# Early stages of a conv-attention and slot-FFN block rebuilt: convolution read from PSUM, tokens transposed back from channels, column-tiled last layer of the bias network, GpSimd work in pieces

## The chip, the cores and the metric

The kernel runs on the 8 cores of one Trainium2 chip, two images of the batch of 16 on each core, with no exchange between cores. The metric is the device time in microseconds of the slowest core.

## What is computed

Two blocks with residuals. For each image of 256 channels by 16x16 pixels:

```
x   = x + conv(ln_c(x))            # deformable attention in 4 patches of 8x8 pixels
t   = tokens(x)                    # 256 tokens of 256 channels
out = t + ffn(ln_t(t))             # soft mixture of slots

conv: xn      = layernorm over channels, * ln_g + ln_b
      q       = grouped 1x1 projection of xn (8 groups, 16 channels each)
      offsets = tanh(W2 gelu(depthwise 6x6 conv, stride 4, of q)) * 4     # 4 keys per patch
      kv      = bilinear samples of xn at grid + offsets; k, v = projections of kv
      bias    = W3 relu(W2 relu(W1 sign(pos) log1p|pos| + b1) + b2) + b3  # hidden width 64
      out     = out_w (softmax(q k * scale + bias) v) + out_b
ffn:  xn      = rms_norm(t) * gamma_x;  se = rms_norm(slot_embeds) * gamma_slot   # 1024 slots
      logits  = xn se^T;  dispatch = softmax over tokens;  combine = softmax over slots
      out     = combine (gelu((dispatch^T xn) W1) W2)
```

pos runs over every pair of a query (64 per patch) and a key (4 per patch), for 8 groups: the bias network is evaluated at 256 x 4 x 8 points per image.

## The kernel before, in words

Everything is written by hand: each engine (TensorE = PE, VectorE = DVE, ScalarE = ACT, GpSimd = POOL, SyncE = SP) has its own list of calls at the end of its function, works through it strictly in order, and waits on semaphores. Work of one engine can therefore be held up by whatever stands before it in its list.

**Stages.** (1) `norm`: statistics of the token tiles, `rstd` by a power on POOL, the normalized tokens `xn_tok`; PE transposes them (L1272), ACT applies gain and offset per channel into `xn_ch` (L952). (2) `queries`: two half-width matmuls (L1281, each writes 64 of the 128 PSUM partitions), ACT copies the result to `q` (L940), and `offset_conv` on DVE multiplies `q` by the taps (L522) and sums (L528). (3) ACT: gelu (L962); PE: offsets by group (L1289, for the bias network) and for every pixel (L1297, for the sampling); ACT tanh; DVE and ACT make the positions `pos_in` (L549 to L592) and the sampling weights `w_samp`. Beside this DVE applies `ln_g` and `ln_b` to the tokens in two passes over 128x1024 (L504, L510), because the samples are taken from tokens. (4) The bias network, in 16 chunks of 512 columns: `layer1` (L1354, one matmul in the fp32r format; L1349 and L1350 in the first chunks), relu `bias_h1` on ACT (L997), `layer2` (L1368 adds the bias b2 as a 32-row matmul, L1371 is four matmuls with the hidden activations as weights, 128 columns each), then relu and the product with w3 (either one op on DVE, L621, or ACT L1003 followed by POOL L339), and `bias_sum` on DVE (L630) adds up 64 hidden channels. Between the chunks stand the samples (L1308), keys and values (L1319, L1322), scores (L1331), the transposes of the slot embeddings (L1508, after DVE has scaled them, L609), and for image 0 the attention output (L1380, L1385, L1393), its residual, the second norm and the transposes `prep_channels` (L1402). (5) From `logit(0, 0)` on (L1255, `split_product`: each product is three fp32r matmuls of high and low parts), the slot FFN of both images; the attention of image 1 ends in between. Its lists are the same in both kernels, apart from the pieces named below.

**Numbers of passes.** A matmul of plain fp32 operands shows as two passes in the trace (x8 for four matmuls), one of fp32r as one.

**Filling.** `keep_clock(n)` (L1266) issues n matmuls on a blank tile whose result nobody reads.

**PSUM.** Banks 0 to 3 belong to the queries and the bias network, two buffers per layer; banks 4 to 7 are a ring, used in the order of the table `RING_USES`: a step takes the next bank and waits until the use four places earlier has been read.

**DMA.** All loads are issued by SP in one order: image 0, the first small operands (which hold the identity and the query weights), image 1, the others, the slot embeddings, the weights.

Of the kernel before, what the change touches and what calls it, by code (L numbers as in the profile page):

```python
# [27 lines left out]
P = 128  # L28
# [42 lines left out]
def _columns(widths):  # L71
# [13 lines left out]
    ("cpb_w1", PAIRS * P), ("mask_head", GROUPS), ("off_w2_all", 2 * P), ("cpb_b1", 1), ("cpb_w2", P), ("cpb_b2", P)]  # L85
_FOR_SAMPLES = [
    ("ln_g", DIM), ("ln_b", DIM), ("grid", 2 * PJG), ("pixel", 2), ("mask_window", 2), ("mask_half", 2 * GROUPS),
    ("cpb_w3", P), ("wk", 2 * P), ("wv", 2 * P), ("cpb_b3", 1)]
# [4 lines left out]
WIDTH = _columns(_FOR_QUERIES + _FOR_BIAS + _FOR_SAMPLES + _FOR_REST)  # L93
# [8 lines left out]
def moments(dve, n, stats_ready, sums_ready, mv_ready, stats, sums, mv):  # L102

    dve.wait_ge(sums_ready[0], sums_ready[1])
    wait(dve, mv_ready, 3 * n)
    dve.tensor_tensor(sums[:, :, 0:2], stats[:, :, 1:3], stats[:, :, 4:6], ALU.add).then_inc(stats_ready, 1)
    dve.tensor_tensor(sums[:, :, 2], stats[:, :, 1], stats[:, :, 4], ALU.subtract).then_inc(stats_ready, 1)
    dve.wait_ge(stats_ready, 2 * n + 2)
    dve.tensor_scalar(mv[:, :, 0], sums[:, :, 0], 0.5, None, ALU.mult).then_inc(mv_ready, 1)
    dve.scalar_tensor_tensor(mv[:, :, 2], sums[:, :, 2], 0.25, sums[:, :, 2], ALU.mult, ALU.mult)\  # L110
        .then_inc(mv_ready, 1)
    dve.wait_ge(mv_ready, 3 * n + 2)
    dve.scalar_tensor_tensor(mv[:, :, 1], sums[:, :, 1], 1.0 / DIM, mv[:, :, 2], ALU.mult, ALU.add)\
        .then_inc(mv_ready, 1)

# [30 lines left out]
def program(nc, x, small, w1, w2, slot_embeds, out):  # L149

    TERMS = ((0, 0), (1, 0), (0, 1))
    with ExitStack() as scope:
# [10 lines left out]
        cols = sb("small_operands", [P, WIDTH])  # L163
# [19 lines left out]
        p_stats, p_sums, p_mv = sb("p_stats", [P, TILES, 6]), sb("p_sums", [P, TILES, 3]), sb("p_mv", [P, TILES, 3])  # L183
        p_guard, p_var, p_rn = (sb(n, [P, TILES]) for n in ("p_guard", "p_var", "p_rn"))
# [16 lines left out]
        se_square = h_f[:].rearrange("p i (e d) -> p (i e) d", d=DIM)  # L201
# [98 lines left out]
        with nc.Block() as block:  # L300
# [20 lines left out]
            def _(pool):  # L321
# [1417 lines left out]
```

## Time and profile before

| | |
|---|---|
| median of 3 runs | 211.77 us (211.09 to 212.22) |
| time of the profiled execution | 211.3 us |
| its span, slowest core (core 2) | 209.5 us; cores 206.9 to 209.5 us |
| mean granted TensorE clock, by core | 0.967 to 0.992; core 2: 0.967 |
| busy: PE / DVE / ACT / POOL | 194.2 / 118.0 / 95.1 / 80.6 us |
| bytes moved | 6.48 MB, nearly all before 22 us |
| first `layer2` matmul starts | 28.09 us |
| `logit(0, 0)` starts | 67.17 us |
| `up(0, 0)` starts | 81.56 us |

The span is counted from the first instruction of the core to its last; 1.8 us of the execution's time lie around it. All times below are on this axis.

### The profile page before, as it was taken

To read this page: it belongs to the slowest core of one execution; us is meant where nothing else is said; L and a number is where in the kernel's file an instruction comes from. 1 tells how busy PE (TensorE), PEld (TensorE's weight loads), DVE (VectorE), ACT (ScalarE), POOL (GpSimd) and SP (SyncE) were. 2 spreads that over 40 slices of the span, in tenths; PEclk is the share of its full clock that TensorE was granted. 3 is DMA by queue.
4 is the path that set the end of the run, shared out by engine and by line. 5 is a ranking of instruction groups with operands and counts; after the bars stand their busy time and mean duration, and the time that the engine had idled before them with its cause. 6 is when DMAs were issued, how large, how long until landed. Compare 5 with 4: busy or idle time off the path is not lost.

```text
span 209.5 us, 3124 instructions; the slowest of 8 cores (206.9 to 209.5 us)
## 1 busy us (share of the span) xinstructions
PE 194.2 (93%) x1165; PEld 162.9 (78%) x1165; DVE 118.0 (56%) x233; ACT 95.1 (45%) x189; POOL 80.6 (38%) x79
## 2 busy tenths in 40 slices
PE   7256999999999999989999999999999999999994
PEld 5133678677677886879889887889899888999994
DVE  2449862889989799657714627909661212222251
ACT  2041777655465379752332517597630331312240
POOL 2196229947246100442742404004170333444400
PEclk9958599999999999999999999999999999999999
DMA  5997000051000000000000000000001000000001
GB/s 120 274 270 218 20 0 3 0 150 55 0 0 0 0 3 0 0 2 3 2 0 3 2 0 0 3 0 0 0 3 50 0 3 0 0 0 3 0 0 50
DMA packets 4062, 6.48 MB, mean 31 GB/s; under 512 B 208, under 2 KB 3408, under 8 KB 4048
## 3 DMA queue, kind: packets, MB, share of 16 engines
q1 hardware_dynamic: 4048, 6.29, 10.8%
q8 instruction: 9, 0.15, 0.3%
q14 instruction: 5, 0.04, 0.1%
HBM read 5.76 MB, written 0.52 MB: 30 GB/s over the span
## 4 chain that ended last, share of the span: by engine, by line
PE 77%; DVE 9%; DMA 3%; ACT 3%; POOL 3%; issue 2%; SPq 0%; ACTq 0%; DVEq 0%; POOLq 0%
PE bank L1255 58%; PE bank L1371 4%; DMA xs<-x 3%; PE bank L1455 2%; PE bank L1446 2%; PE bank L1368 2%; PE bank L1266 2%; DVE h L522 1%; DVE xn_tok L489 1%; PE bank L1436 1%; DVE xn_f L698 1%; POOL disp_hi L347 1%; PE bank L1297 1%; PE bank L1354 1%; DVE bias L630 1%
## 5 line engine op out<-in xcount | busy, mean ns | idle before, releaser
L357 POOL TENSOR_TENSOR hidden_lo<-h_f,hidden_hi 128x512 fp32r<-128x512 f32 x32 | 41.5, 1298 | 80.8 <-DVE hidden_hi L777 80.8
L777 DVE CAST hidden_hi<-h_f 128x512 fp32r<-128x512 f32 x32 | 21.5, 674 | 48.4 <-ACT h_f L1086 48.2
L1086 ACT ACTIVATE h_f<-bank,col_rec 128x512 f32<-128x512 f32 x32 | 21.8, 689 | 53.0 <-PE bank L1255 51.4
L1255 PE MATMUL bank<-comb_hi,hidden_hi 128*128 128x256 f32 x128 | 36.9, 288 | 0.7 <-issue 0.7
L1255 PE MATMUL bank<-comb_lo,hidden_hi 128*128 128x256 f32 x128 | 36.2, 283 | 0.0
L1255 PE MATMUL bank<-comb_hi,hidden_lo 128*128 128x256 f32 x128 | 36.2, 283 | 0.0
L1255 PE MATMUL bank<-z_hi,disp_hi 128*128 128x512 f32 x64 | 25.8, 403 | 0.3 <-issue 0.3
L1255 PEld LDWEIGHTS bank<-comb_hi,hidden_hi 128*128 128x128 f32 x128 | 24.4, 191 | 1.1 <-POOL hidden_lo L357 0.9
L1255 PE MATMUL bank<-z_hi,disp_lo 128*128 128x512 f32 x64 | 25.2, 393 | 0.0
L1255 PE MATMUL bank<-z_lo,disp_hi 128*128 128x512 f32 x64 | 25.2, 393 | 0.0
L1255 PEld LDWEIGHTS bank<-comb_hi,hidden_lo 128*128 128x128 f32 x128 | 24.5, 191 | 0.2
L1255 PEld LDWEIGHTS bank<-comb_lo,hidden_hi 128*128 128x128 f32 x128 | 24.5, 191 | 0.0
L1371 PE MATMUL bank<-small_operands,h 128*128 128x128 f32 x128 | 18.5, 288 | 0.0
L1371 PEld LDWEIGHTS bank<-small_operands,h 128*128 128x128 f32 x128 | 15.5, 191 | 3.9 <-issue 3.9
L339 POOL TENSOR_TENSOR h<-h,small_operands 128x512 f32<-128x512 f32 x11 | 12.0, 1101 | 10.3 <-ACT h L1003 10.3
L1266 PE MATMUL bank<-blank 128*128 128x512 f32 x33 | 13.2, 552 | 1.5 <-POOL blank L427 1.5
L1255 PEld LDWEIGHTS bank<-z_hi,disp_hi 128*128 128x128 f32 x64 | 12.0, 188 | 3.1 <-issue 0.7
L1255 PEld LDWEIGHTS bank<-z_lo,disp_hi 128*128 128x128 f32 x64 | 12.0, 187 | 2.8
L1255 PEld LDWEIGHTS bank<-z_hi,disp_lo 128*128 128x128 f32 x64 | 12.1, 188 | 2.1
L630 DVE TENSOR_REDUCE bias<-h 128x8 f32<-128x512 f32 x16 | 10.3, 675 | 4.7 <-POOL h L339 4.7
L997 ACT ACTIVATE h<-bank,small_operands 128x512 f32<-128x512 f32 x16 | 11.0, 684 | 3.1 <-PE bank L1350 1.9
L1266 PEld LDWEIGHTS bank<-blank 128*128 128x128 f32 x33 | 8.6, 273 | 4.1 <-POOL blank L427 1.5
(175 smaller groups left out, 374.6 us busy)
## 6 DMA issues: line engine op xcount, KB each, us to landing
w_in<-w SPq DMA_DIRECT2D x2, 1024.0 KB, 11.8
logits<-slot_embeds SPq DMA_DIRECT2D x1, 1024.0 KB, 17.0
small_operands<-small SPq DMA_DIRECT2D x1, 842.5 KB, 11.1
small_operands<-small SPq DMA_DIRECT2D x1, 602.5 KB, 9.0
xs<-x SPq DMA_DIRECT2D x2, 256.0 KB, 4.9
out<-xs SPq DMA_DIRECT2D x4, 128.0 KB, 1.7
small_operands<-small SPq DMA_DIRECT2D x1, 385.0 KB, 17.5
small_operands<-small SPq DMA_DIRECT2D x1, 212.5 KB, 4.5
```

The lines of the kernel that those rows point to most:

```text
L339: pool.tensor_tensor(buf, buf, col("cpb_w3").unsqueeze(1).broadcast_to([P, KEYS, P]), ALU.mult)\
L357: pool.tensor_tensor(lo, h_f[:, i % 2], hi.bitcast(F32), ALU.subtract).then_inc(g.h_lo_ready, 1)
L630: dve.tensor_reduce(bias[:, TILES * m + t, :, 2 * pair:2 * pair + 2], h2[:, n % H2_BUFS].rearrange("p (j i m) -> p j i m", j=KEYS, i=2), a ...
L777: dve.tensor_copy(h_p[s % 2][0][:, fh * BANK:(fh + 1) * BANK], h_f[:, i % 2]).then_inc(g.h_hi_ready, 1)
L997: act.activation(h1[:, n % 2], ps_pre[n % 2], ACT.Relu, bias=col("cpb_b1")).then_inc(g.h1_ready, 1)
L1086: act.activation(h_f[:, i % 2], ring_bank("up", p, i)[:], ACT.Gelu, scale=col_rec[:, p, i // 2:i // 2 + 1])\
L1255: last = pe.matmul(ps, stationary[u], moving[v], start=first and i == 0 and j == 0, stop=final and i == len(steps) - 1 and j == len(TERMS) ...
L1266: pe.matmul((ring[RING_BANKS - 1] if bank is None else bank)[:], blank[:, 0:P], blank[:], start=True, stop=True)
L1368: pe.matmul(ps.rearrange("p (j m) -> p j m", m=P), b2_sum[:], b2_rows[:].unsqueeze(1).broadcast_to([BLOCK, KEYS, P]), start=True, stop=False)
L1371: last = pe.matmul(ps[:, tile(j)], h1[:, n % 2, tile(j)], col("cpb_w2"), start=False, stop=j == KEYS - 1)
L1446: last = pe.transpose(ps[:, tile(e)], dispT[:, 4 * half + e, tile(t)], ident)
L1455: last = pe.transpose(ps[:, e * TOK + t * P:e * TOK + (t + 1) * P], logits[:, t, tile(2 * k + e)], ident)
```

## The change

**Loads.** The first small operands are now loaded through ACT's DMA queue, and so are two columns of 128 values (b2 and w3, one value per partition, 4 bytes each). The blocks on SP's queue no longer hold `ln_g`, `ln_b` and the broadcast b2 and w3.

**Norm.** `bn_aggr`, once per tile, takes the place of the five small ops of `moments` (and, in the second norm, of two more).

**Convolution.** `offset_conv` reads the queries in PSUM; the copy to `q` comes later on ACT. PE transposes `xn_ch` back into tokens (`tokens`, L1259 of the new kernel) and ACT copies them out; the two DVE passes of `ln_g` and `ln_b` are gone. `keep_clock` goes from 6, 4, 4, 2 and 7 matmuls to 4, 2, 3, 1 and none.

**Bias network.** `layer2` has the weights stationary and one matmul of 512 columns; b2 is added in the relu. The product with w3 is now on PE: `layer3` writes four pairs of groups of one token tile to one bank, each matmul with 32 weight columns to its own 32 partitions; ACT copies the bank, PE transposes it (`bias_by_token`), and DVE adds two numbers per key and pair to the scores. The chunks now run over the pairs of one token tile, then the next tile. Of the 16 relus of layer 2 DVE does 14, ACT two. POOL has none of this work any more.

**POOL.** It scales the slot embeddings (DVE did), splits `w1` in four pieces, adds `out_b` in two (of 128x512, for image 1 only after the first four `hidden_low`), and the splitting of `cpb_w1` is partly on ACT.

**Late pieces.** `layer3(3)` and `bias_by_token(3)` stand between the logits of image 0.

```diff
 def offset_conv(m):
-    dve.wait_ge(g.q_ready, m + 1)
+    dve.wait_ge(g.q_ps_ready, m + 1)
-    qv = q[:].rearrange("p (n y x) -> p n y x", n=IMAGES * PATCHES, y=WIN)[:, part]
+    qv = ps_q[m][:, 0:TOK].rearrange("p (n y x) -> p n y x", n=PATCHES, y=WIN)
...
+def tokens(m):                                   # PE
+    pe.wait_ge(g.xn_ch_ready, HALVES * m + HALVES)
+    ps = take_bank(pe, "tokens", m)
+    for t in range(TILES):
+        for h in range(HALVES):
+            last = pe.transpose(ps[:, t * DIM + h * P:t * DIM + (h + 1) * P],
+                                xn_ch[:, m, h * TOK + t * P:h * TOK + (t + 1) * P], ident)
+    last.then_inc(g.tokens_ps_ready, 1)
...
 def layer2(n):
-    pe.matmul(ps.rearrange("p (j m) -> p j m", m=P), b2_sum[:],
-              b2_rows[:].unsqueeze(1).broadcast_to([BLOCK, KEYS, P]), start=True, stop=False)
-    for j in range(KEYS):
-        last = pe.matmul(ps[:, tile(j)], h1[:, n % 2, tile(j)], col("cpb_w2"), start=False, stop=j == KEYS - 1)
-    last.then_inc(g.h2_ps_ready, 1)
+    pe.matmul(ps, col("cpb_w2"), h1[:, n % 2], start=True, stop=True).then_inc(g.h2_ps_ready, 1)
+
+def layer3(t):
+    done = sum(i not in H2_ON_ACT for i in range(PAIRS * t + PAIRS))
+    pe.wait_ge(g.h2_dve_ready, done)
+    wait(pe, g.h2_act_ready, PAIRS * t + PAIRS - done)
...
+    ps = take_bank(pe, "last", 0, t)
+    for pair in range(PAIRS):
+        last = pe.matmul(ps[pair * BLOCK:(pair + 1) * BLOCK], w3_pair[:], h2[:, (PAIRS * t + pair) % H2_BUFS],
+                         start=True, stop=True)
+    last.then_inc(g.last_ready, 1)
+
+def bias_by_token(t):
+    pe.wait_ge(g.bias_rows_ready, t + 1)
+    ps = take_bank(pe, "lastT", 0, t)
+    for key in range(KEYS):
+        last = pe.transpose(ps[:, tile(key)], bias_rows[t % 2][:, tile(key)], ident)
+    last.then_inc(g.bias_ready, 1)
...
-def bias_relu_weigh(n):                          # DVE
+def bias_h2(n):
     dve.wait_ge(g.h2_ps_ready, n + 1)
+    dve.wait_ge(g.columns_got, 32)
...
+    dve.tensor_scalar(h2[:, n % H2_BUFS], ps_h2[n % 2], b2_col[:], 0.0, ALU.add, ALU.max).then_inc(g.h2_dve_ready, 1)
...
-    dve.tensor_reduce(bias[:, TILES * m + t, :, 2 * pair:2 * pair + 2],
-                      h2[:, n % H2_BUFS].rearrange("p (j i m) -> p j i m", j=KEYS, i=2), axis=AX_X, op=ALU.add)\
+def bias_sum(t):
+    dve.wait_ge(g.sim_ready, 1)
+    dve.wait_ge(g.bias_ready, t + 1)
+    by_pair = sim[:, t].rearrange("p k (a i) -> p k a i", i=2)
+    rows = ring_bank("lastT", 0, t).rearrange("p (k a r) -> p k a r", k=KEYS, a=PAIRS)
+    dve.tensor_tensor(by_pair, by_pair, rows[:, :, :, 0:2], ALU.add).then_inc(g.sum_ready, 1)
...
+def slot_embeds_scale(half):                     # POOL
+    pool.wait_ge(g.se_sc_done, half + 1)
+    for e in range(4 * half, 4 * half + 4):
+        pool.tensor_scalar(se_n[:, e], se_n[:, e], se_sc[:, e:e + 1], None, ALU.mult).then_inc(g.se_n_done, 1)
...
 # ACT's list
+    act.dma_start(cols[:, 0:FOR_QUERIES], small[:, 0:FOR_QUERIES]).then_inc(g.early, 16)
+    for column, name in ((b2_col, "cpb_b2"), (w3_col, "cpb_w3")):
+        lo, hi = COLS[name]
+        act.dma_start(column[:], small[0:1, lo:hi].rearrange("o p -> p o")).then_inc(g.columns_got, 16)
```

The order moves on two engines at the places that matter below. **PE, from the second chunk on, before** (L1368 and L1371 are layer2, L1354 is layer1, L1308 the samples, L1319 and L1322 keys and values):

```order
L1368 MATMUL bank<-b_rows,b_sum 128x512
L1371 MATMUL bank<-small_operands,h 128x128 x4
L1354 MATMUL bank<-disp_hi,cpb_w 128x512
L1308 MATMUL bank<-w_samp,xn_tok 128x64 x8
L1368 MATMUL bank<-b_rows,b_sum 128x512
L1371 MATMUL bank<-small_operands,h 128x128 x4
L1354 MATMUL bank<-disp_hi,cpb_w 128x512
L1368 MATMUL bank<-b_rows,b_sum 128x512
L1371 MATMUL bank<-small_operands,h 128x128 x4
L1354 MATMUL bank<-disp_hi,cpb_w 128x512
L1319 MATMUL bank<-kv_m,small_operands 64x256 x2
L1322 MATMUL bank<-small_operands,kv_m 128x128 x4
```

and **PE at the same place now**, from the fifth chunk on (L1344 is layer2, L1333 layer1, L1286 the samples, L1355 the four column tiles of layer3, L1297 and L1300 keys and values, L1364 the transposes of `bias_by_token`):

```order
L1344 MATMUL bank<-h,small_operands 128x512
L1333 MATMUL bank<-disp_hi,cpb_w 128x512
L1286 MATMUL bank<-w_samp,xn_tok 128x64 x8
L1344 MATMUL bank<-h,small_operands 128x512
L1333 MATMUL bank<-disp_hi,cpb_w 128x512
L1355 MATMUL bank<-h,w_pair 32x512 x4
L1297 MATMUL bank<-kv_m,small_operands 64x256 x2
L1300 MATMUL bank<-small_operands,kv_m 128x128 x4
L1344 MATMUL bank<-h,small_operands 128x512
L1333 MATMUL bank<-disp_hi,cpb_w 128x512
L1364 MATMUL bank<-small_operands,h_f 128x128 x4
```

The samples moved from after the second chunk to after the fifth, and each fourth chunk is followed by layer3 and, one step later, by four transposes.

**POOL in the bias stage, before** (L347 positions, L402 to L408 norms of the slot embeddings, L339 the product with w3, L421 the low part of w1):

```order
L347 TENSOR_TENSOR disp_hi<-pos_in 128x512 x2
L402 TENSOR_SCALAR se_sm<-se_ss 128x4
L405 TENSOR_TENSOR se_rn<-se_sm,minus_half 128x4
L408 TENSOR_SCALAR se_sc<-se_rn 128x4
L347 TENSOR_TENSOR disp_hi<-pos_in 128x512 x2
L339 TENSOR_TENSOR h<-h,small_operands 128x512
L421 TENSOR_TENSOR w_lo<-w_in,w_hi 128x1024
L339 TENSOR_TENSOR h<-h,small_operands 128x512
```

and **now** (L325 positions, L371 the scaling, L379 `out_b`, L386 the low part of w1, L318 the power of the second norm):

```order
L325 TENSOR_TENSOR disp_hi<-pos_in 128x512 x4
L358 TENSOR_SCALAR se_sm<-se_ss 128x4
L361 TENSOR_TENSOR se_rn<-se_sm,minus_half 128x4
L364 TENSOR_SCALAR se_sc<-se_rn 128x4
L371 TENSOR_SCALAR logits<-logits,se_sc 128x256 x4
L358 TENSOR_SCALAR se_sm<-se_ss 128x4
L361 TENSOR_TENSOR se_rn<-se_sm,minus_half 128x4
L364 TENSOR_SCALAR se_sc<-se_rn 128x4
L371 TENSOR_SCALAR logits<-logits,se_sc 128x256 x4
L379 TENSOR_TENSOR xs<-xs,small_operands 128x512
L386 TENSOR_TENSOR w_lo<-w_in,w_hi 128x512 x2
L318 TENSOR_TENSOR p_rn<-p_var,minus_half 128x2
```

POOL's eleven products with w3 are gone, and the eight scalings of the slot embeddings stand there in one run; the third and fourth position tile wait for `w_samp`, and the second pair of `w1_low` waits until image 0 is normalized.

## Rows read from the trace of the kernel before

**Rows 1.** The page: busy time of PE, and granted clock in 40 slices of 5.24 us.

```profile
PE 194.2 (93%) x1165; PEld 162.9 (78%) x1165; DVE 118.0 (56%) x233; ACT 95.1 (45%) x189; POOL 80.6 (38%) x79
...
PEclk9958599999999999999999999999999999999999
```

**Rows 2.** The chain that ended last, in order of time: start us, us, what.

```profile
1.72 6.50 DMA xs<-x
...
8.99 0.64 DVE xn_tok L489 x2
...
10.51 0.71 POOL rstd L326
11.25 2.14 DVE xn_tok L489 x2
...
15.22 0.39 ACT q L940
15.64 2.04 DVE h L522 x4
...
18.28 0.79 DVE h L522 x4
19.09 0.58 DVE conv_sum L528
...
20.16 0.54 PE bank L1289 x2
...
24.74 1.71 PE bank L1266 x4
...
52.84 1.60 PE bank L1266 x7
...
67.17 4.47 PE bank L1255 x18
...
81.56 4.47 PE bank L1255 x18
```

**Rows 3.** A stretch of PE: length, busy (count), granted clock, DMA share, GB/s.

```profile
20.00:21.00 1.00, 0.84 (x3) 0.63 0.33 133
```

**Rows 4.** Timeline of PE: start us, us, line, shapes, passes.

```profile
28.09 0.49 PE L1368 MATMUL bank<-b_rows,b_sum 32*128 32x512 f32 x1
28.51 1.16 PE L1371 MATMUL bank<-small_operands,h 128*128 128x128 f32 x8
29.42 0.48 PE L1354 MATMUL bank<-disp_hi,cpb_w 128*128 128x512 f32 x1
29.83 0.50 PE L1368 MATMUL bank<-b_rows,b_sum 32*128 32x512 f32 x1
...
37.38 0.65 PE L1319 MATMUL bank<-kv_m,small_operands 128*64 128x256 f32 x4 [0.51 <-DVE kv_m L601]
...
41.46 1.16 PE L1371 MATMUL bank<-small_operands,h 128*128 128x128 f32 x8
42.55 0.66 PE L1331 MATMUL bank<-k_bd,q 128*64 128x32 f32 x16
...
46.55 0.60 PE L1508 MATMUL bank<-small_operands,logits 128*128 128x128 f32 x4
...
57.63 1.03 PE L1393 MATMUL bank<-small_operands,q 128*128 128x256 f32 x4
```

**Rows 5.** Timeline of POOL.

```profile
17.65 0.61 POOL L391 TENSOR_SCALAR b_low<-b_low,small_operands 32x128 f32<-32x128 f32 x1
...
31.36 1.04 POOL L405 TENSOR_TENSOR se_rn<-se_sm,minus_half 128x4 f32<-128x4 f32 x1
```

**Rows 6.** Timeline of DVE.

```profile
37.84 0.68 DVE L621 SCALAR_TENSOR_TENSOR h<-bank,small_operands 128x512 f32<-128x512 f32 x1
...
70.89 0.21 DVE L639 TENSOR_TENSOR sim<-sim,bias 128x64 f32<-128x64 f32 x1
...
72.12 0.69 DVE L722 TENSOR_REDUCE col_max<-bank 128x2 f32<-128x512 f32 x1 [0.46 <-PE bank L1436]
```

More of the change, by code:

```diff
@@ L479, in variance @@
                         part = slice(TILES * m, TILES * m + TILES)
-                        moments(dve, m, g.sums_ready, (g.stats_ready, TILES * m + TILES), g.mv_ready,
-                                stats[:, part], sums[:, part], mv[:, part])
-                        dve.wait_ge(g.mv_ready, 3 * m + 3)
+                        for t in range(TILES * m, TILES * m + TILES):
+                            dve.wait_ge(g.stats_ready, t + 1)
+                            dve.bn_aggr(mv[:, t], stats[:, t]).then_inc(g.mv_ready, 1)
+                        dve.wait_ge(g.mv_ready, TILES * m + TILES)
                         dve.tensor_scalar(vv[:, part], mv[:, part, 1], 1.0 + LN_EPS, LN_EPS * LN_EPS, ALU.mult, ALU.add)\
@@ L958, in queries, with bias_weights @@
                     copy(q[:, m * TOK:(m + 1) * TOK], ps_q[m][:, 0:TOK]).then_inc(g.q_ready, 1)
+                def tokens(m):
+                    act.wait_ge(g.tokens_ps_ready, m + 1)
+                    copy(xn_tok[:, TILES * m:TILES * m + TILES].rearrange("p t d -> p (t d)"), ring_bank("tokens", m)[:])\
+                        .then_inc(g.xn_tok_ready, 1)
+                def bias_weights():
+                    w = col("cpb_w1")
+                    act.wait_ge(g.for_bias, 16)
+                    act.wait_ge(g.cpb_w1_sign_done, 1)
+                    copy(cpb_w1[:], w, scale=sign[:]).then_inc(g.cpb_w1_hi_done, 1)
+                    act.wait_ge(g.cpb_w1_hi_done, 1)
+                    copy(w, w, scale=col("mask_part")[:, 1:2]).then_inc(g.cpb_w1_mask_done, 1)
                 def offset_gelu():
@@ L1119, in _ @@
                 normed(1)
+                bias_weights()
+                tokens(0)
+                offset_gelu()
                 queries(0)
-                queries(1)
-                offset_gelu()
                 offset_tanh_by_group()
@@ L1125, in _ @@
                 position_log()
+                queries(1)
                 load_table(ACT.Tanh, 2)
@@ L1342, in layer1 @@
                         pe.wait_ge(g.h1_ready, n - 1)
-                    w, i = cpb_w1[:, tile(pair)], TILES * m + t
-                    if n < TILES:
+                    w = cpb_w1[:, tile(pair)]
+                    if n < 2:
                         shape = [P, PJT, WIN, WIN]
@@ L1374, in probabilitiesT, with chunk @@
+                def bias_by_token(t):
[4 more added lines that the diff above has]
+                    last.then_inc(g.bias_ready, 1)
+                def chunk(n):
+                    layer2(n)
+                    if n + 2 < ALL_CHUNKS:
+                        layer1(n + 2)
                 def probabilitiesT(m):
+                    pe.wait_ge(g.attn_ready, 4 * m + 4)
@@ L1572, in _ @@
                 logitT(0, 1)
+                bias_by_token(3)
                 logit(0, 3)
```

443 lines of the change are left out of this document (189 added, 254 removed).

## The prediction

> **What bounds it now.** I read four things. First the page: PE is busy for 93% of the span [rows 1], so what counts is PE's list and the holes in it. Then the chain in order of time [rows 2]. Up to the first layer2 it runs over a load, DVE, POOL, ACT and hardly over PE; from 28.09 us on it is nearly all PE. So there are three stretches. Front: up to the first layer2 at 28.09, bound by latencies. Chunks: 28.09 to `logit(0, 0)` at 67.17, 39.1 us, bound by PE's list with some waits. Rest: from 67.17, bound by PE, and the same list after `up(0, 0)` at 81.56 [rows 2, 4]. Third the clock: the page shows it at half (1.2 GHz) for most of the third and the fifth slice (10.5 to 15.7, 21 to 26), the second time from just after 20, and nearly full in the sixth, up to 31 [rows 1, 3]; I take it as back at 27. PE stood nearly idle before both falls. Last PE's own timeline, which gives a slot (start to next start) for each step [rows 4].
>
> **Front (A).** I follow the chain [rows 2] and move each step.
> - Image 1's load is issued one place (some 0.5 us) earlier, as the small operands leave SP's queue. It took 6.50 us, with all queues full. The two column loads (256 packets of 4 bytes) come in between; the trace has no such load. I take 0.4 us gained, between 0.5 gained and 0.5 lost (one issue slot either way).
> - `bn_aggr` for `moments`: the five ops lie between the end of the first `xn_tok` pair at 9.63 and `rstd` at 10.51, 0.9 us with what follows. Two ops without a chain of waits: 0.4 gained, between 0 and 0.6 (the trace has no bn_aggr).
> - The second pair of `xn_tok` takes 2.14 us against 0.64 for the same work of image 0, while POOL splits cpb_w1. POOL's list now has only a sign there, and the rest waits for ACT, which comes to it later: 1.5 gained.
> - Conv(0) starts at 15.64, after ACT's copy of 0.39; read from PSUM it saves that copy. It starts at 15.64 - 0.4 - 0.4 - 1.5 - 0.4 = 12.9.
> - The chain then waits for conv(1). Its queries now stand behind `tokens(0)` on PE: q(0) at 12.9, four transposes at half clock 0.9, queries 1.1, so q(1) at 14.9. Conv(1) is 0.79 + 0.58, with something for PSUM 1.5: done at 16.4, gelu as before. Before, this point was 19.67. So 3.2 gained. The conv of image 0 (2.04, also slowed) no longer matters.
> - On PE `tokens(1)` and four `keep_clock` (0.43 each at half clock: 1.71 for four) now end at about 17.2, later than the gelu. The offset matmul goes from 20.16 to about 17.2: 3.0 gained. ACT's copies of cpb_w1 and `tokens(0)` end before the gelu is due and cost nothing; if the conv were 2 us quicker they would be next.
> - Before `layer1(0)` stand three `keep_clock` (before four): 0.4. The first layer2 starts at 24.8: **A = -3.3**, between -4.4 (full clock here) and -1.5 (load and bn_aggr at their bad ends, PSUM reads no quicker).
>
> **Chunks (B).** Slots before [rows 4]: L1368 28.09 to 28.51 = 0.42, L1371 to 29.42 = 0.91, layer1 to 29.83 = 0.41.
> - New layer2: two passes over 512 columns. Four passes over 256 took 0.88 to 1.0 (L1393, 57.63), so 0.22 a pass, 0.43 for 512: 0.87 us, say 0.89. Against 0.42 + 0.91 = 1.33 that is 0.44 less, x16 = -7.0.
> - layer3: four matmuls of 32 weight columns and 512 data columns. Two 64-column halves over 256 columns (L1319, four passes) took 0.65 where four full-width passes took 1.03 [rows 4]: the halves run side by side. I take the same for four quarters: two passes of 0.43, and 0.19 before them, 1.05 us. Ends: 0.87 and 3.5 (side by side without loss; one after the other). I take the low one because it is the form nearest to L1319. Three stand in this stretch: +3.2.
> - `bias_by_token`: four transposes, 0.53 each with its start (L1508's four passes show as 0.60 with their tail [rows 4]); three: +1.6.
> - `keep_clock(7)` goes: -1.6 [rows 2]. What it filled is the wait for the attention of image 0; by my table DVE has it ready at 48.2 while PE arrives at 48.2, so nothing comes back.
> - The waits go from 1.5 us to about 0.5: `kv_m`'s 0.51 [rows 4] and others go, since DVE loses sixteen sums and eight scalings.
> - The clock: the chunks now begin at 24.8. If the clock falls at 20 as before [rows 3] and is back at 27, the first 2 us go at half speed: +0.95 (0 if it does not fall).
> - Sum: -7.0 + 3.2 + 1.6 - 1.6 - 1.0 + 0.95 = -3.9, and -0.3 since fewer slots wait for a weight load: **B = -4.2**; `logit(0, 0)` at 67.2 - 3.3 - 4.2 = 59.7.
>
> Cover: each chunk takes PE 1.28; DVE's relu takes 0.68 (L621, the same read from PSUM) [rows 6]. ACT has its relu and some 0.6 of other work per chunk, which is close; it is what would bound next. POOL: after the sampling weights (30.4) two position tiles 2.4, norms 1.7 (1.04 of it the power), then eight scalings. A scaling with one value per partition over 128 columns took 0.61 [rows 5]; over 256 I take 1.15, between 0.6 and 1.5. Done at 45.7, wanted by PE at about 48.7: 3.0 us of slack.
>
> The Trainium skill ("TensorEngine Tiling (Array Packing)", Key Properties) says that changing the tiling mode drains TensorE, which speaks against layer3: it adds eight changes. The row agrees that there is a price, and it is small: L1371's eight passes start at 41.46 and take 0.91, and the half-width L1331 starts at 42.55, 0.18 later [rows 4]. That is the 0.19 above. The same page gives up to 4x for 32 columns (Theoretical Speedup), by which layer3 is at its low end; no row here shows more than two tiles side by side.
>
> **Rest (C).** `layer3(3)` 1.05 and `bias_by_token(3)` 0.53 are on PE's path. DVE takes `col_max` of image 0 only after `bias_sum(3)` and the softmax of image 1 (from 70.89 to 0.46 before 72.12, 0.8 us [rows 6]). Before, `col_max` came 4.95 after `logit(0, 0)` (67.17 to 72.12). Now: four logits less one 4.2, layer3 1.05, two logitT 0.9, four transposes 0.55, sum and softmax 1.0 = 7.7. DVE works without a gap from `col_max` to what `up(0, 0)` waits for, so the delay of 2.7 goes through: **C = +2.7**, between 1.6 (PE's two steps alone) and 3.5. POOL's `biased(1)` (1.2 us) falls in a hole of 6 us after the first four `hidden_low`; it costs nothing. After `up(0, 0)` the lists are the same.
>
> **Sum.** -3.3 - 4.2 + 2.7 = -4.8. Against the profiled execution's 211.3 that is **206.5 us**; that execution is 0.5 below the median of the three (211.77), and from there the sum would give 207.0. A change within 0.5% (1.1 us) is about what a measurement cannot tell from none.
>
> **Rivals.**
> 1. *The four column tiles run one after the other.* Each layer3 is 8 passes of 0.43, 3.5 instead of 1.05: +2.45, four times 9.8, all on PE: 216.3, slower. It decides from 2.25 us per layer3. Against it: the halves of L1319 start together. For it: no four tiles in the trace. 5%. If only two run at once, 1.75: +2.8, 209.3. 8%.
> 2. *The clock does not fall in the front.* Cores 0 and 1 have a higher mean clock over the span than core 2 (0.984 and 0.992 against 0.967), and with the shorter idle gaps of PE it could hold everywhere: 0.95 in B and about 1.1 in A: 204.4. Against it: the filling is thinner, 10 instead of 23 blanks. 20%.
> 3. *POOL becomes the bound.* If a scaling takes 2.0 us, the last is ready at 52.5 instead of 48.7: 3.8 lost, 210.3, no change. It decides from 1.5. 7%. The Trainium skill ("SBUF — State Buffer", SBUF: two separate sides) has DVE and GpSimd share one port pair under an exclusive lock. The row for it is the 2.14 against 0.64 [rows 2]: by that rule POOL's long run of scalings would block DVE in ops that read SBUF on both sides. DVE's work in that stretch reads PSUM, and L621 kept its 0.68 beside POOL's w1_low at 37.84 [rows 6], so I charge nothing.
> 4. *The gain of the front is not real*: the load of image 1 is late behind the column loads or the clock falls later and longer: A only -1.5, 208.3. 5%.
>
> **Chances.** Forecast 55%, rival 1 in its two forms 5 and 8, 2: 20, 3: 7, 4: 5. Faster by over 0.5% (under 210.7): all but the serial tiles and POOL, with a little taken off for waits that I miss: 0.86. Same 0.08 (POOL). Slower 0.06. The range goes from 203.0 (the clock holds, and A and B at their good ends) to 210.0; it leaves out the serial tiles and most of POOL.
>
> **What would show it.** In the new profile: first layer2 near 24.8; the second `xn_tok` pair at 0.7; layer2 plus layer1 at 1.28 a chunk; L1355 at about 1.05 per four matmuls, with four starts at nearly the same time; `logit(0, 0)` near 59.7 and `up(0, 0)` near 76.8; POOL's L371 near 1.15 each. I am wrong if L1355's four spread over more than 2 us, if PE waits for the slot embeddings (L1504) or for ACT's relu (L951) between chunks, or if the gap from `logit(0, 0)` to `up(0, 0)` grows by more than 3.5.

## The result, and the profile after

| | before | after |
|---|---|---|
| median | 211.43 us (210.53 to 212.22, 4 runs) | 203.5 us (202.58 to 203.77, 4 runs) |
| ratio | | 0.963, 95% interval 0.9599 to 0.966 |
| span of the profiled execution, core 2 | 209.5 us | 200.8 us |
| first `layer2` starts, core 2 | 28.09 | 24.47 |
| `logit(0, 0)` starts, core 2 | 67.17 | 55.69 |
| `up(0, 0)` starts, core 2 | 81.56 | 72.83 |

The kernel is 7.9 us faster; the prediction said 206.5 us, 203.0 to 210.0. The slowest core of the profiled execution after (203.29 us) is core 3 with a span of 201.4 us; core 2 is given in the table because it is the core of the rows ahead of the prediction. Ratios are taken from the executions in which no die shows a lowered clock. By its three stretches the 8.7 us of core 2 are A = -3.6 (forecast -3.3), B = -7.9 (forecast -4.2) and C = +2.7 (forecast +2.7); from `up(0, 0)` on both need 128.0 us. So nearly the whole miss lies in the chunks. By the medians over the eight cores A is only -2.5 (first `layer2` at 26.59 before, 24.12 after), B -7.8 and C +2.8: core 2 was a bad core of the kernel before, as told below.

The page of the kernel after, busy times, granted clock of core 3 and the groups of layer2 and of DVE's relu (columns of a group: out<-in, count | busy, mean ns | idle before, what ended it); it answers to [rows 1, 6]:

```profile
PE 186.7 (93%) x1096; PEld 149.8 (74%) x1096; DVE 99.7 (49%) x204; ACT 94.9 (47%) x188; POOL 70.1 (35%) x72
...
PEclk9999999999999999999999999999999999999999
...
L1344 PE MATMUL bank<-h,small_operands 128*128 128x512 f32 x32 | 16.9, 610 | 0.1
...
L570 DVE TENSOR_SCALAR h<-bank,b_col 128x512 f32<-128x512 f32 x14 | 10.4, 750 | 6.6 <-PE bank L1344 5.1
```

PE is still busy 93% of a shorter span. DVE lost 18.3 us of work, POOL 10.5. The clock row holds a trap: four transposes in the front take 1.05 us on this core (15.02 to 16.07 in the chain below), as long as on core 2 at the granted clock 0.50 (14.32 to 15.37). They ran at half speed (1.2 GHz) though the row shows nines; cores 3 and 7 both show it so.

The chain that ended last, core 3, in order of time (start us, us, what), which answers to [rows 2]:

```profile
1.21 8.59 DMA xs<-x
9.82 0.75 DVE stats L435 x2
12.86 1.11 PE bank L1240 x4
13.97 1.05 PE bank L1249 x4
15.02 1.05 PE bank L1259 x4
16.07 1.08 PE bank L1249 x4
17.17 0.78 DVE h L468 x4
...
26.47 0.86 PE bank L1344 x2
27.55 0.86 PE bank L1344 x2
...
33.94 1.00 PE bank L1355 x8
```

The front still begins with the load of image 1, and it lands later than before, not earlier: on core 2 the statistics of image 1 start at 9.19, before at 8.24. From 12.86 on PE is on the chain: transposes, queries, tokens, queries, as the forecast said of conv(1). The first chunks then follow each other every 1.09 us.

Core 2, granted clock and busy times in stretches of the front (length; busy (count) of PE, PEld, DVE, ACT, POOL; clock; DMA share; GB/s), which answers to [rows 3]:

```profile
11.00:13.00 2.00, 1.26 (x7) 0.77 (x5) 0.73 (x2) 1.02 (x2) 0.90 (x2) 0.50 1.01 287
...
19.00:21.00 2.00, 0.57 (x3) 0.25 (x2) 1.70 (x6) 1.97 (x5) 0.00 (x0) 1.00 0.25 102
21.00:23.00 2.00, 1.58 (x7) 1.01 (x7) 1.81 (x5) 1.97 (x4) 0.04 (x1) 1.00 0.02 8
```

The first fall of the clock is still there, the second one (0.63 from 20 on before, [rows 3]) is gone, although PE is busy for only 0.57 of 2 us from 19 to 21. In the kernel before, six of the eight cores show a second fall and cores 4 and 6 do not; in the kernel after none does. The same stretch of the kernel before, core 2 and below it core 4:

```profile
21.00:23.00 2.00, 1.89 (x5) 1.00 (x4) 1.76 (x6) 1.97 (x4) 0.00 (x0) 0.50 0.10 43
```

```profile
21.00:23.00 2.00, 1.43 (x6) 1.25 (x7) 1.76 (x6) 1.96 (x5) 0.00 (x0) 1.00 0.04 16
```

PE's timeline on core 3, which answers to [rows 4]:

```profile
26.30 1.02 PE L1344 MATMUL bank<-h,small_operands 128*128 128x512 f32 x2
26.76 0.80 PE L1333 MATMUL bank<-disp_hi,cpb_w 128*128 128x512 f32 x1
27.39 1.02 PE L1344 MATMUL bank<-h,small_operands 128*128 128x512 f32 x2
...
33.87 1.06 PE L1355 MATMUL bank<-h,w_pair 128*32 128x512 f32 x8
34.86 0.65 PE L1297 MATMUL bank<-kv_m,small_operands 128*64 128x256 f32 x4
```

A chunk that follows another is 27.39 - 26.30 = 1.09 us, three passes of 512 columns with 0.23 for layer1's and 0.43 for each of layer2's, and nothing between them. A chunk next to another step takes up to 1.24. layer3 is 34.86 - 33.87 = 0.99 us for eight passes, 0.12 a pass where one of layer2's takes 0.43.

POOL and DVE on core 3, the scaling of the slot embeddings, and what stands between the transposes of layer3(3) and `col_max` (answers to [rows 5, 6]):

```profile
33.58 3.63 POOL L371 TENSOR_SCALAR logits<-logits,se_sc 128x256 f32<-128x256 f32 x4
```

```profile
63.73 0.19 DVE L578 TENSOR_TENSOR sim<-sim,bank 128x32 f32<-128x32 f32 x1 [3.28 <-PE bank L1364]
...
64.40 0.68 DVE L667 TENSOR_REDUCE col_max<-bank 128x2 f32<-128x512 f32 x1
```

Four scalings take 3.63, 0.91 each. `col_max` starts 8.06 after `logit(0, 0)` (56.34) where it started 4.95 after it before. DVE stood idle for 3.28 us ahead of it and then did the attention's sum first.

### The profile page after: what moved, and what is told of

Read it like the earlier page. It is cut to its first block, busy times and chain, and to the rows that moved or that the text cites. A ratio compares the mean times of both kernels' runs of the same rounds, so it can differ in the third digit from the quotient of the medians.

```text
span 201.4 us, 2978 instructions; the slowest of 8 cores (199.5 to 201.4 us)
## 1 busy us (share of the span) xinstructions
PE 186.7 (93%) x1096; PEld 149.8 (74%) x1096; DVE 99.7 (49%) x204; ACT 94.9 (47%) x188; POOL 70.1 (35%) x72
## 4 chain that ended last, share of the span: by engine, by line
PE 83%; DVE 6%; DMA 4%; ACT 3%; issue 2%; POOL 0%; SPq 0%; DVEq 0%; ACTq 0%
PE bank L1223 59%; PE bank L1344 7%; DMA xs<-x 4%; PE bank L1355 2%; PE bank L1442 2%; PE bank L1451 2%; PE bank L1432 1%; PE bank L1333 1%; PE bank L1249 1%; PE bank L1389 1%; DVE col_max L667 1%; PE bank L1504 1%; PE bank L1286 1%; ACT dispT L1010 1%; PE bank L1364 1%
## 5 line engine op out<-in xcount | busy, mean ns | idle before, releaser
L1344 PE MATMUL bank<-h,small_operands 128*128 128x512 f32 x32 | 16.9, 610 | 0.1
L570 DVE TENSOR_SCALAR h<-bank,b_col 128x512 f32<-128x512 f32 x14 | 10.4, 750 | 6.6 <-PE bank L1344 5.1
L1333 PE MATMUL bank<-disp_hi,cpb_w 128*128 128x512 f32 x14 | 11.2, 797 | 0.0
L1010 ACT ACTIVATE dispT<-bank,col_neg 128x256 f32<-128x256 f32 x16 | 7.4, 475 | 4.8 <-DVE col_neg L670 4.8
L1234 PE MATMUL bank<-blank 128*128 128x512 f32 x20 | 8.0, 538 | 1.5 <-POOL blank L392 1.5
L1223 PE MATMUL bank<-w_hi,slot_embT_hi 128*128 128x256 f32 x32 | 9.1, 285 | 0.0
## 6 DMA issues: line engine op xcount, KB each, us to landing
out<-xs SPq DMA_DIRECT2D x4, 128.0 KB, 1.7
```

Of the source, the lines that this page charges most:

```text
L570: dve.tensor_scalar(h2[:, n % H2_BUFS], ps_h2[n % 2], b2_col[:], 0.0, ALU.add, ALU.max).then_inc(g.h2_dve_ready, 1)
L1010: act.activation(dispT[:, slot], ring_bank("logitT", p, k)[:, e * TOK:(e + 1) * TOK], ACT.Exp, bias=col_neg[:, slot:slot + 1], accum_out=c ...
L1223: last = pe.matmul(ps, stationary[u], moving[v], start=first and i == 0 and j == 0, stop=final and i == len(steps) - 1 and j == len(TERMS) ...
L1234: pe.matmul((ring[RING_BANKS - 1] if bank is None else bank)[:], blank[:, 0:P], blank[:], start=True, stop=True)
L1333: pe.matmul(ps_pre[n % 2], w, pos_all[:, i], start=True, stop=True).then_inc(g.pre1_ready, 1)
L1344: pe.matmul(ps, col("cpb_w2"), h1[:, n % 2], start=True, stop=True).then_inc(g.h2_ps_ready, 1)
```

## Experiments

All were run beside the kernel before on the same chip; ratios are to it, with the 95% interval. In us against the kernel after means the difference of the two ratios times 211.4. Marks are medians over the eight cores of one profiled execution, since a core's mark moves by 1 us with its load: image 0 there (first statistics) 7.07 after and 3.80 before; image 1 there 8.54 and 7.66; gelu 17.42 and 18.88; first layer1 22.67 and 24.96; `logit(0, 0)` 55.37 and 65.64; `col_max` 63.42 and 70.57. The arrival of image 1 also differs from run to run: in the nine kernels with the loads of after its median is between 8.19 and 9.20.

### The chunk: is it the mode of TensorE? zero128, zero32

The chunk was 1.09 and not 1.28, and before its slot was 1.74 where its passes explain less. Both kernels add to each layer2 a product of zeros, once with 128 rows and once with 32 rows, the form of L1368 of the kernel before. They add nothing to the result. The edit, abridged:

```diff
-pe.matmul(ps, col("cpb_w2"), h1[:, n % 2], start=True, stop=True)
+pe.matmul(ps, blank[0:R, 0:P], blank[0:R, :], start=True, stop=False)   # R = 128 or 32
+pe.matmul(ps, col("cpb_w2"), h1[:, n % 2], start=False, stop=True)
```

> The changed kernel, with one more matmul ahead of each layer2: a blank of 128 rows added into the same bank (it adds zero), in all 16 chunks. Theory M (what the old layer2 lost beside its passes was the change of tiling mode around its 32-row bias matmul; a step in the same mode hides its weight load): each costs one pass, 0.23 us, 16 x 0.23 = 3.7, so about 207.2 us, and L1333 to the blank shows no gap. Rival W (any further step exposes a weight load of 0.18): 16 x 0.42 = 6.7, 210.2 us.

> The same blank, but of 32 rows, as the old bias matmul had. Theory M: the mode changes twice per chunk and 0.18 us is exposed each time, 0.23 + 0.36 = 0.6 per chunk, 9.5 in all, about 213.0 us, 6 us more than with 128 rows. Rival W: the rows do not matter, the same time as with 128 rows.

Measured: zero128 205.42 us, 0.9728 (0.9694 to 0.9761), +2.1 against after. zero32 211.01 us, 0.9993 (0.9975 to 1.0012), +7.7. The same 16 products of zeros cost 5.6 us more with 32 rows than with 128. PE's weight loads of zero128, core 1, and below it those of zero32, core 2 (timeline of PEld: start us, us, line, shape, then idle time before):

```profile
26.62 0.19 PEld L1344 LDWEIGHTS bank<-blank 128*128 128x128 f32 x1 [0.24 <-issue]
26.85 0.42 PEld L1345 LDWEIGHTS bank<-h,small_operands 128*128 128x128 f32 x2
27.52 0.19 PEld L1333 LDWEIGHTS bank<-disp_hi,cpb_w 128*128 128x128 f32 x1 [0.24 <-issue]
```

```profile
26.75 0.18 PEld L1344 LDWEIGHTS bank<-blank 32*128 32x128 f32 x1 [0.56 <-issue]
27.18 0.30 PEld L1345 LDWEIGHTS bank<-h,small_operands 128*128 128x128 f32 x2 [0.24 <-issue]
27.71 0.19 PEld L1333 LDWEIGHTS bank<-disp_hi,cpb_w 128*128 128x128 f32 x1 [0.24 <-ACT h L951]
28.46 0.18 PEld L1344 LDWEIGHTS bank<-blank 32*128 32x128 f32 x1 [0.56 <-issue]
```

And the matmuls of the same stretches, zero128, then zero32:

```profile
26.85 0.40 PE L1344 MATMUL bank<-blank 128*128 128x512 f32 x1
27.09 1.02 PE L1345 MATMUL bank<-h,small_operands 128*128 128x512 f32 x2
```

```profile
26.75 0.50 PE L1344 MATMUL bank<-blank 32*128 32x512 f32 x1
27.18 1.12 PE L1345 MATMUL bank<-h,small_operands 128*128 128x512 f32 x2
27.74 0.79 PE L1333 MATMUL bank<-disp_hi,cpb_w 128*128 128x512 f32 x1
28.46 0.50 PE L1344 MATMUL bank<-blank 32*128 32x512 f32 x1
```

With 128 rows the weight load of the zeros (26.62) runs 0.23 before its matmul (26.85), under the pass ahead. With 32 rows load and matmul start together at 26.75 and 28.46, and the full-height load behind it (27.18) starts with its matmul as well: the 0.18 to 0.19 of a load stand open twice in a chunk. The chunk takes 28.46 - 26.75 = 1.71 against 1.33. Sixteen times 0.38 is 6.1 us, and 5.6 were measured. The sign needs care: layer1's load (27.52 and 27.71) also starts within 0.03 us of its matmul, in both kernels, and nothing is lost there; the proof is the step of the chunk against the sum of its passes. So it is shown that a 32-row product among full-height ones costs two exposed weight loads, about 0.19 us each. That the cause is the change of tiling mode, and not the 32 rows themselves, is argued from the full-height load behind it, which is exposed as well. The kernel before paid it twice a chunk for its bias of 32 rows: its steps of 0.42 and 0.41 [rows 4] are a pass of 0.23 and a load of 0.19. The Trainium skill ("TensorEngine Tiling (Array Packing)", Key Properties) says that a change of mode drains TensorE, and I had cited it against layer3. These rows agree with it, but it speaks for this change: it adds 8 changes and takes 32 away.

zero128 expected more of the whole than came: 16 passes of 0.23 are 3.7 us, 2.1 arrived in the time and 2.5 in the stretch from layer1 to `logit(0, 0)`. By PE's starts the steps of layer1, layer2 and the zeros do take 3.7 us more; 0.56 us of waits between the chunks are gone, and other steps behind them (transposes, the output projection) take 0.6 less.

### The mode alone, in the kernel before: before_rows128

The edit, abridged (POOL also zeroes the two tiles first):

```diff
-b2_rows, b2_sum = at("b2_rows", [BLOCK, P], F32R), at("b2_sum", [BLOCK, P], F32R)
+b2_rows, b2_sum = at("b2_rows", [P, P], F32R), at("b2_sum", [P, P], F32R)   # zero below row 32
```

> The kernel before, with one thing changed: the tiles of the b2 matmul (L1368) have 128 rows, zero below the 32, so that it no longer changes TensorE's tiling mode. Theory M: each of the 16 chunks loses 0.36 to 0.38 us of exposed weight loads, up to 5.8 us, less what then turns into waits for ACT, DVE and POOL (POOL's product with w3 takes 1.09 and DVE's sum 0.68 per chunk): 2 to 5 us faster than before. Rival: the gain of the new layer2 came from its fewer passes and not from the mode: no change.

Measured: 211.42 us, 1.0002 (0.998 to 1.0025): my expectation missed. The mechanism is in the trace. PE, core 2 of this kernel:

```profile
43.48 0.47 PE L1371 MATMUL bank<-b_rows,b_sum 128*128 128x512 f32 x1 [0.19 <-DVE h L624]
43.78 1.05 PE L1374 MATMUL bank<-small_operands,h 128*128 128x128 f32 x8
...
44.91 0.60 PE L1511 MATMUL bank<-small_operands,logits 128*128 128x128 f32 x4
```

The step from bias to transposes is 44.91 - 43.48 = 1.43, where before it was 0.43 + 0.91 + 0.32 = 1.66 in the same place (44.89 to 46.55), and from 29 to 67 us PE is busy 32.6 instead of 36.7 us. But the stretch got faster by 1.1 us only (`logit(0, 0)` at 64.56 by the median). The stretch from 40 to 50 us, first in this kernel, then in the kernel before, core 2 (PE, PEld, DVE, ACT, POOL, clock, DMA, GB/s):

```profile
40.00:50.00 10.00, 9.81 (x85) 8.89 (x84) 9.80 (x16) 6.58 (x15) 7.26 (x8) 1.00 0.34 107
```

```profile
40.00:50.00 10.00, 10.00 (x74) 7.52 (x73) 8.85 (x18) 5.82 (x13) 5.93 (x7) 1.00 0.35 106
```

DVE goes from 8.85 to 9.80 of 10 us and becomes the bound; keys and values now wait 1.59 us for DVE's `kv_m`, where they waited 0.51 [rows 4]. From the first layer2 to `logit(0, 0)` PE's steps alone sum to 32.4 us, 37.6 before, and its waits to 5.5, 1.4 before; on core 2 all but 0.5 of them end with DVE. So about 5 us of PE time were bought, and 1.1 came out at `logit(0, 0)`. In the kernel after DVE is busy 16.8 of the 26.7 us from 28.9 to 55.6, so there PE's saving can count. The remaining 1.1 us is lost on the slowest core, which sets the time. In the eleven executions behind the ratio the span of the median core is 207.25 us (median of the executions), 208.1 before, and that of the slowest 209.4, 209.3 before. In the profiled one seven of eight spans are 205.3 to 207.5 us. On core 3 (209.6) PE is busy 0.46 of the 2 us from 52 to 54, its granted clock is 0.71 in the next 2 us and 0.50 in the 2 after, and it takes 1.3 us longer than the median core from layer2 to `logit(0, 0)`. The other ten executions have no trace, so for them the clock is not shown.

### Do the four column tiles run at once? l3full

The edit, abridged (the weights of each pair stand in a 128-column tile of their own, zero elsewhere):

```diff
-last = pe.matmul(ps[pair * BLOCK:(pair + 1) * BLOCK], w3_pair[:], h2[...], start=True, stop=True)
+last = pe.matmul(ps[:], w3_pair[:, pair], h2[...], start=pair == 0, stop=pair == PAIRS - 1)
```

> layer3 without column tiles: the same weights stand in a 128-column tile that is zero elsewhere, and four full-width matmuls add into one bank. Theory: they run one after the other, 8 passes of 0.43 = 3.45 us instead of 1.0, four times 2.45 = 9.8 on PE's path, about 213.3 us. Rival: part of it is hidden by waits of PE for ACT or DVE in this stage, which are under 1 us in all, so at least +8.5.

Measured: 212.59 us, 1.0056 (1.0037 to 1.0076), +9.0 against after, and 0.6% above the kernel before. Its layer3 on core 1 (timeline of PE):

```profile
35.13 3.60 PE L1356 MATMUL bank<-h,w_pair 128*128 128x512 f32 x8
38.66 0.65 PE L1298 MATMUL bank<-kv_m,small_operands 128*64 128x256 f32 x4
```

3.53 instead of 0.99 us for the same eight passes of 512 columns. Three of these lie ahead of `logit(0, 0)` (+7.1 us in the marks), the fourth behind it (+2.3). The tiles run side by side, and without that the whole change would be worth nothing. That is rival 1, priced at 9.8 and measured at 9.0.

### Front: the loads. early_sp, cols_late_early_sp

```diff
+sp.dma_start(cols[:, 0:FOR_QUERIES], small[:, 0:FOR_QUERIES])      # between the images, both kernels
+sp.dma_start(column[:], ...)                                       # behind the small blocks, the second only
-act.dma_start(cols[:, 0:FOR_QUERIES], small[:, 0:FOR_QUERIES])     # both
-act.dma_start(column[:], ...)                                      # the second only
```

> The first small operands go back to SP's queue, between the two images; the two column loads stay on ACT's. Theory Q (the block on a second queue shares the DMA engines with image 0 and delays it): image 0 is there at 3.9 instead of 7.1 us, image 1 at about 8.0 instead of 8.5 (median of the cores), the first layer2 0.5 earlier, 203.0 us. Rival C (the 256 packets of 4 bytes of the columns are what delays the images): image 0 stays near 7, no change or, as image 1 is issued later, 0.4 slower.

> As early_sp, and the two column loads are issued by SP after the third block of small operands, behind everything that the front waits for. Theory C2 (the 4-byte packets share the DMA engines with image 1): image 1 is there at about 7.5 instead of 8.1 us (median of the cores), first layer1 0.5 earlier than in early_sp, 202.6 us. Rival: image 1 is bound by the bytes ahead of it; no change against early_sp, 203.1.

Measured: early_sp 203.13 us, 0.9632 (0.9592 to 0.9672), no difference in the time that could be told. Its marks move: image 0 at 3.98 (7.07 after), image 1 at 8.09 (8.54), layer1 at 21.98 (22.67). cols_late_early_sp 202.12 us, 0.96 (0.9577 to 0.9623): image 1 at 7.40, layer1 at 21.22, `logit(0, 0)` at 53.91, which is 1.5 before after's. So the small block on ACT's queue holds up image 0 by 3.1 us, which costs little, as the chain starts at image 1. By these medians it holds up image 1 by 0.45, and the columns by another 0.7. Neither step is shown by itself: 8.09 is only 0.1 below the lowest of the nine kernels with the loads of after (8.19 to 9.20), and `combined`, which has the loads of cols_late_early_sp, has image 1 at 7.86. Both changes together are clear (7.40 and 7.86). In the time, the interval of cols_late_early_sp still meets that of after; `combined` against colmax_first differs by these loads alone and shows 0.9 us, with intervals that don't meet. Of the 826 packets of core 2 from 4 to 9 us 311 are under 512 bytes after, 76 of 534 with the columns late. By these medians 256 packets of 4 bytes, 1 KB in all, hold up a load of 256 KB by 0.2 to 0.7 us (7.86 or 7.40 against 8.09). Whether by their number or by their queue was not told apart.

### Front: the port and the copy. pool_cpb, conv_copy

pool_cpb gives POOL the whole splitting of `cpb_w1` again, as before; conv_copy lets ACT copy the queries ahead of the convolution, as before (its copy of the tokens of image 0 then comes behind the gelu). The edits, abridged:

```diff
+pool.tensor_copy(cpb_w1[:], w); pool.tensor_tensor(w, w, cpb_w1, ALU.subtract)         # pool_cpb
+pool.tensor_tensor(w, w, in_low, ALU.mult); pool.tensor_tensor(cpb_w1[:], cpb_w1, in_high, ALU.mult)
-bias_weights()                                                                         # ACT
```

```diff
-dve.wait_ge(g.q_ps_ready, m + 1)                                                       # conv_copy
+dve.wait_ge(g.q_ready, m + 1)
```

> The changed kernel with POOL doing all the splitting of cpb_w1 again, right after the second rstd. Theory P (POOL's reads block DVE): the second pair of xn_tok takes 2.1 instead of 0.7 us and the first layer1 starts 1.4 later: about 204.8 us. Rival: POOL now gets its operands later than the xn_tok pair runs (for_bias lands later), so nothing is blocked: 203.4.

> The changed kernel with ACT's copy of the queries back ahead of the convolution, which reads SBUF again. Theory: the copy of image 1's queries is on the chain: 0.4 later from the gelu on, 203.9 us. Rival: no change, since PE's blanks end later than the gelu anyway.

Measured: pool_cpb 204.95 us, 0.9707 (0.9687 to 0.9728), +1.6. The two pairs of `xn_tok` on core 2 of pool_cpb, DVE:

```profile
10.11 0.72 DVE L454 TENSOR_SCALAR xn_tok<-xs,mv,rstd 128x256 f32<-128x256 f32 x2
...
12.00 2.02 DVE L454 TENSOR_SCALAR xn_tok<-xs,mv,rstd 128x256 f32<-128x256 f32 x2 [0.81 <-POOL rstd L311]
```

The second pair takes 2.02 instead of 0.73 while POOL splits. On core 0, where image 1 came early and the pair was done at 10.1, it took 0.73 and that core lost nothing. That is the 2.14 against 0.64 of [rows 2], undone and redone. The Trainium skill ("SBUF — State Buffer", SBUF: two separate sides) has DVE and GpSimd share a port pair under an exclusive lock, and the row agrees. conv_copy 203.89 us, 0.9654 (0.9631 to 0.9676); from image 1 to the gelu it takes 9.18 instead of 8.76, the 0.4 that was forecast, and `logit(0, 0)` is as much later. The interval meets that of after, so the time alone doesn't show it.

### Front: the filling and the clock. no_fill

```diff
-keep_clock(4)
-keep_clock(2)
-keep_clock(3)
-keep_clock(1)
```

> The changed kernel without the ten blank matmuls between the queries and layer2. Theory F (they keep the clock where the two transposes and queries alone do not): the granted clock falls again near 20 on some cores and the first chunks go at half speed, +1 us or more in the chunk stage of those, slowest core about 204.5. Rival: PE has enough work now; layer1 waits for the positions and not for PE, so no change.

Measured: 203.54 us, 0.9665 (0.9642 to 0.9688), +0.7, which the intervals don't separate. The trace does. Core 2 (columns as above):

```profile
19.00:21.00 2.00, 0.25 (x2) 0.12 (x1) 1.41 (x5) 1.68 (x4) 0.00 (x0) 0.50 0.10 42
...
23.00:25.00 2.00, 1.81 (x5) 1.18 (x4) 1.31 (x2) 0.97 (x3) 1.57 (x2) 0.50 0.00 0
```

Without the ten blanks the clock of this core stays at half from the first fall to beyond 25 us; on core 4 it comes back near 16 (1.00 from 16 to 18) and falls again (0.50 from 19 to 20). Cores 0, 1, 3 and 5 do the same, with the second fall between 19 and 20.5. The first layer2 comes 7.04 to 7.28 us behind the gelu instead of 6.53 (medians 7.05 and 6.53), on five cores the chunks begin on the slow clock and take 0.6 to 1.2 us longer, and `logit(0, 0)` comes 1.1 us later by the medians (56.48). So the filling does not always bring the clock back: five cores get it back without, and in the kernel after core 2 is at 0.86 in the half microsecond ahead of 17, while its first blank starts at 16.91. What the filling that is left does, on every core that shows it, is hold the clock until the chunks, and it is enough.

### Rest: the order on DVE. colmax_first

```diff
-bias_sum(3)
-softmax(1)
 col_maxima(0, 0); col_maxima(0, 1)
+bias_sum(3)
+softmax(1)
```

(ACT's exponentials of the two follow in the same order.)

> DVE and ACT take the column maxima and exponentials of image 0 ahead of the last bias sum and the softmax of image 1. If the delay of col_max after that softmax is what goes through to up(0, 0), up(0, 0) comes 0.8 us earlier and the time is 202.7; if PE's own list (layer3 and the transposes) sets it, no change.

Measured: 202.05 us, 0.9587 (0.9566 to 0.9608), -0.9, with intervals that just meet. `col_max` comes 6.43 after `logit(0, 0)` instead of 8.05, and `up(0, 0)` 16.30 instead of 17.13, 0.83 earlier on every core. Core 6, DVE:

```profile
61.97 0.69 DVE L667 TENSOR_REDUCE col_max<-bank 128x2 f32<-128x512 f32 x1 [2.33 <-PE bank L1432]
```

It now waits for PE's logits (L1432), not for the transposes of layer3(3). The chain in order of time on core 2 shows why 0.8 comes out and not 1.6, first in the kernel after, then in this one:

```profile
62.53 0.45 PE bank L1364 x4
...
63.08 0.20 DVE sim L578
...
65.34 0.70 DVE logits L659
...
66.14 1.24 PE bank L1432 x8
```

```profile
62.27 0.44 PE bank L1364 x4
62.70 2.80 PE bank L1223 x12
65.50 0.87 PE bank L1432 x8
```

In the kernel after the chain leaves PE at 62.98 for DVE and comes back at 66.14. Here it stays on PE from the logits to 71.45, 0.28 ahead of `up(0, 0)`, so an even earlier `col_max` can't bring more. The order on DVE was thus 0.83 of the 2.7 of C.

### POOL's work: dve_scales

```diff
-slot_embeds_scale(half)     # POOL, at both places
+slot_embeds_scale(half)     # DVE
```

> The slot embeddings are scaled on DVE again (eight ops, between the relus of layer2), all else as in the changed kernel. Theory: in the changed kernel both engines have room in this stage, so the move to POOL is worth little: within 0.5 us of 203.5. Rival: the relus wait behind the scalings and PE for them, 2 to 3 us slower.

Measured: 203.28 us, 0.9652 (0.9631 to 0.9673); `logit(0, 0)` at 55.55 (55.37). DVE's scalings take 1.14 in each of two runs of four, and it has room for them. Moving them to POOL is worth nothing that shows, and rival 3 was far off.

### What adds up: combined

Columns late, the small block on SP, `col_max` first.

> The changed kernel with all first loads on SP's queue, the columns behind them, and the column maxima ahead of the last bias sum. If the two gains add (1.1 in the front, 1.0 to 1.4 before up(0, 0)): 200.9 us. If the front gain is lost in waits: 202.0.

Measured: **201.55 us** (201.41 to 202.03), 0.9543 (0.9529 to 0.9557), 1.8 us below the kernel after, whose interval it doesn't touch. It is 0.65 above what was expected from adding the parts. Against colmax_first (202.05 us) it adds the loads alone, 0.9 us, and against cols_late_early_sp (202.12 us) the order on DVE alone, 1.2 us, both with intervals that don't meet, so each of the two is shown in the time as well. It beats both kernels.

## Why the prediction held, and where it didn't

**Front.** The total was right on core 2 (-3.6 against -3.3), but by luck, as two errors cancel.
- *Load of image 1*: forecast 0.4 earlier with 0.5 lost as the bad end, measured 0.9 later by the medians (7.66 to 8.54), 0.95 on core 2. Missed, and outside its own bounds. The columns and the small block together are the cause: with both undone image 1 comes at 7.40 or 7.86, about where the kernel before has it.
- *Statistics to gelu*: 11.46 to 8.75 on core 2, -2.7; by the forecast's terms (bn_aggr, `xn_tok`, the convolution, everything but the load) -2.8. Right; of it the port is shown (1.3 in the row, 1.6 in the time), the copy only in the marks.
- *Gelu to layer2*: forecast 0.1 gained, measured 1.9 (8.39 to 6.53). In the kernel before four blanks stood at half clock behind the offsets [rows 2] and layer1 waited for them; I had counted one blank less as 0.4. Now three at full clock end before DVE's positions do. It is the clock and not the number of blanks: cores 4 and 6 of the kernel before kept the full clock here and took 6.59 with all their blanks, against 6.53 now, while its other cores took 6.85 to 9.23. That is what rival 2 had put at 1.1. no_fill gives the other side: at half clock and with no blanks the stretch takes 7.28. So blanks cost time here only while the clock is down.

**Chunks.** The terms layer3 (1.05, measured 0.99), `bias_by_token` (0.53, measured 0.44) and `keep_clock(7)` (1.6, measured 1.76) held. The miss of 3.7 us is nearly all made of these:
- *The slots of layer1 and layer2*: they sum to 27.0 us before and 17.9 after, -9.0, where -7.3 was forecast (with the 0.3 for weight loads). I had taken the 0.41 of layer1 from the kernel before as its price in the new one. It was a pass of 0.23 and a weight load laid open by a 32-row matmul next to it, as zero32 shows; I had written the gain of "fewer slots wait for a weight load" down as 0.3. So 1.28 a chunk became 1.09 where chunks follow each other, and 1.17 on the average. Of these 1.7 us some 0.6 is only where the mark falls: the first record of `logit(0, 0)` starts at 55.69, while by the chain on core 2 the last passes of layer2 run to 56.26.
- *The clock*, charged with 0.95 and costing nothing.
- *The rest*: layer3 and the transposes 0.5 less than forecast, and 0.4 in other steps (the samples, the values, the attention output, the transposes of the second norm) which I had left unchanged.

POOL's scalings were at 0.91, not 1.15, and had no one waiting. (Its end at 45.7 in the forecast is more than the terms give: 30.4 + 2.4 + 1.7 + 9.2 = 43.7, or 45.4 with the norms of both halves.)

**Rest.** +2.7 as forecast, but the reason given was wrong, and the match is luck. I had said that `col_max` comes 2.7 later and that this delay goes through to `up(0, 0)`. It came 3.1 later (8.05 after `logit(0, 0)` by the medians, 4.94 before), and only 0.83 of that went through (colmax_first). The other parts of the 2.75 on core 2 are PE's two steps, 0.99 and 0.44, and about 0.6 of the mark named above.

**Rivals.** Rival 1 (serial tiles) is refuted by layer3's 0.99, and l3full gives its price as 9.0. Rival 2 (the clock holds) came true for the second fall but not for the first, and two cores of the kernel before had no second fall either. Rival 3 is refuted by dve_scales. Rival 4 happened in its first half (the load was late) and was outweighed.

## What to carry to other kernels

Before you carry the slot of an instruction into a new order, ask which part of it belongs to its neighbour: set the step from one start to the next against the sum of its passes, and look in the rows of the weight loads which one starts with its matmul instead of ahead of it. A saving on PE counts only as far as the engine behind it has room; in the kernel before, waits for DVE took most of it back, and one slow core the rest. And keep small loads of many tiny packets behind the load that starts the chain.

## Hardware that I had not expected

- One small matmul of 32 rows among full-height ones lays open two weight loads of 0.18 to 0.19 us: 0.38 us on top of its own pass of 0.23 (zero32 against zero128).
- Four tiles of 32 columns in plain fp32 ran side by side: eight passes of 512 columns in 0.99 us, 3.53 at full width.
- The granted clock kept its full level through a stretch of 2 us with PE busy 0.57 (19 to 21), and in no_fill it was at half through the same stretch with 0.25. PE was busy 1.68 of the 2 us ahead in the one, 1.13 (at half clock) in the other. On core 4 of no_fill it fell near 19, after PE had been busy 0.49 of the 2 us from 16 and not at all from 18 to 19.
- The clock row of core 3 showed nines through a stretch in which each four transposes took 1.05 us from start to start, the pace of half clock on core 2. Durations are the surer sign of the clock.
